# Sums of the second product shared by VectorE and GpSimd, gates split around the copy of P5, bo added in attention

**Trace summary.** One profiled execution on the slowest core, in us unless ns is written; L12 is line 12 of the kernel. 1 busy time (PEld: TensorE's weight loads), 2 busy tenths in 40 slices (PEclk: granted clock), 3 DMA queues, 4 the chain that ended last, 5 costly groups with the idle time before them and its releaser, 6 DMA issues.

```text
span 2739.8 us, 60684 instructions
## 1 busy us (share of the span) xinstructions
PE 2441.2 (89%) x21010; PEld 2277.1 (83%) x21010; DVE 1659.9 (61%) x2851; ACT 1331.4 (49%) x3663; POOL 1985.6 (72%) x1856
## 2 busy tenths in 40 slices
PE   4999999999999996678888888889799988898987
PEld 3888888888888885678888888889788888898886
DVE  4877777777777765645445445445655554555544
ACT  2666666666666665444444444444433333333332
POOL 3777777777777775754454454455889999999998
PEclk8999999999999998899999999999899999999998
DMA  7444444444444431322222222223534343443432
GB/s 214 135 143 129 136 138 126 133 148 130 130 146 129 129 110 59 112 101 101 100 108 100 100 108 100 100 108 116 173 124 139 126 134 122 125 143 122 134 126 93
DMA packets 252139, 338.89 MB, mean 124 GB/s; under 512 B 24448, under 2 KB 165888, under 8 KB 251904
## 3 DMA queue, kind: packets, MB, share of 16 engines
q1 hardware_dynamic: 251904, 336.00, 37.4%
HBM read 235.03 MB, written 100.93 MB: 123 GB/s over the span
## 4 chain that ended last, share of the span: by engine, by line
POOL 28%; issue 16%; PE 6%; DVE 5%; ACT 3%; POOLq 1%; DVEq 0%; DMA 0%; SPq 0%; ACTq 0%
POOL gu L161 8%; POOL gbuf L161 6%; POOL rd L1143 3%; POOL r L193 3%; POOL hTf L161 3%; PE up L1358 2%; POOL gu L1101 2%; PE up L1360 2%; PE up L1359 2%; POOL gu L1100 1%; ACT gu L1178 1%; DVE r L212 1%; POOL part_u L1143 1%; POOL part_p L1143 1%; DVE gu L1263 1%
## 5 line engine op out<-in xcount | busy, mean ns | idle before, releaser
L1358 PE MATMUL up<-T,wc 128*128 128x256 f32 x1792 | 528.0, 295 | 126.6 <-ACT p1c L1165 74.1
L1360 PE MATMUL up<-T,wc 128*128 128x256 f32 x1792 | 513.7, 287 | 0.0
L1359 PE MATMUL up<-T,wc 128*128 128x256 f32 x1792 | 512.1, 286 | 0.0
L1358 PEld LDWEIGHTS up<-T,wc 128*128 128x128 f32 x1792 | 346.4, 193 | 146.3 <-ACT p1c L1165 81.1
L617 POOL TENSOR_TENSOR s<-s,rinv 128x512 f32<-128x512 f32 x256 | 266.3, 1041 | 240.8 <-DVE rinv L747 240.5
L1358 PE MATMUL up<-wc,gs 128*128 128x256 f32 x1280 | 373.2, 292 | 33.8 <-DVE gs L1327 33.7
L674 ACT ACTIVATE s<-s,nmx 128x128 f32<-128x128 f32 x1024 | 395.9, 393 | 8.1 <-issue 5.3
L1359 PE MATMUL up<-wc,gs 128*128 128x256 f32 x1280 | 366.0, 286 | 0.0
L1360 PE MATMUL up<-wc,gs 128*128 128x256 f32 x1280 | 365.3, 285 | 0.0
L1359 PEld LDWEIGHTS up<-T,wc 128*128 128x128 f32 x1792 | 347.4, 194 | 0.0
L1360 PEld LDWEIGHTS up<-T,wc 128*128 128x128 f32 x1792 | 344.7, 192 | 0.0
(11 more groups left out here) (177 smaller groups left out, 6926.2 us busy)
## 6 DMA issues: line engine op xcount, KB each, us to landing
bias<-in_bias SPq DMA_DIRECT2D x128, 512.0 KB, 5.4
gated<-gu SPq DMA_DIRECT2D x128, 512.0 KB, 2.6
adab<-ada_rows SPq DMA_DIRECT2D x64, 512.0 KB, 5.3
gbuf<-gated SPq DMA_DIRECT2D x64, 512.0 KB, 3.6
gu<-gated SPq DMA_DIRECT2D x64, 512.0 KB, 3.6
xin<-in_x SPq DMA_DIRECT2D x32, 512.0 KB, 4.4
resid<-rout SPq DMA_DIRECT2D x64, 256.0 KB, 2.0
r<-resid SPq DMA_DIRECT2D x16, 1024.0 KB, 6.0
```

The source lines that it names most:

```text
L1358: pe.matmul(out_ap, sh, mh, start=start, stop=False)
L1359: pe.matmul(out_ap, sh, ml, start=False, stop=False)
L1360: return pe.matmul(out_ap, sl, mh, start=False, stop=stop)
```

**Old kernel.**

- time, median of 3: 2739.57 us (2738.11 to 2740.08)
- the profiled execution's own time: 2741.64 us
- its span in the trace: 2739.8 us
- mean granted TensorE clock: 0.963
- TensorE matmul busy: 2441.2 us (89%)
- VectorE busy: 1659.9 us (61%)
- ScalarE busy: 1331.4 us (49%)
- GpSimd busy: 1985.6 us (72%)

**Computes.**

```python
x = _ln(src) * (1.0 + scale) + shift
...
probs = softmax(where(src_mask, -inf, q @ k.T / sqrt(32) + attention_bias))
x = x + (ctx @ Wo + bo)
h = _ln(x) * g2 + beta2
ff = _gelu2(h @ W1 + b1) @ W2 + b2       # _gelu2(x) = x * sigmoid(1.702 * x)
return x + ff
```

**Change tried.**

- In down, the first two of the four sums of a unit are done by VectorE and the other two by GpSimd; the last of GpSimd's waits for VectorE's. They are done three units ahead instead of two. `s_third` is a new semaphore, waited for by ScalarE.
- In up, the gate of a unit is issued as two parts with the copy of P5 of the next unit between them. Transposes, copies, sums and splits of the next group's rows are moved to other units, and its statistics and normalization to the end of the group before.
- bo is added to each batch in attention by VectorE, in front of the store, instead of on GpSimd in up. The first group's rows go into a tile of their own and are loaded and normalized up to three pairs of batches earlier; there are four tiles in place of three for the raw columns of W1.
- After the last unit, VectorE does four and GpSimd four of the eight final additions, instead of GpSimd all eight.

```diff
     def load(self, sp, n):
         at_least(sp, self.xt_done, n * 4)
-        sp.dma_start(self.r[:, :, :], self.rows[:, bass.ds(n * self.NB, self.NB), :]).then_inc(self.r_in, DMA)
-
-    def add_bo(self, pool, n, b):
-        at_least(pool, self.r_in, (n + 1) * DMA)
-        pool.tensor_tensor(self.r[:, b, :], self.r[:, b, :], self.bo_bc[:, :], ALU.add).then_inc(self.bo_added, 1)
...
     def statistics(self, dve, n, b):
-        at_least(dve, self.bo_added, n * self.NB + (b + 1))
-        dve.bn_stats(self.st[:, b, :], self.r[:, b, :]).then_inc(self.bn_done, 1)
+        at_least(dve, self.r_in, (n + 1) * DMA)
+        dve.bn_stats(self.st[:, b, :], self.of(n)[:, b, :]).then_inc(self.bn_done, 1)
...
     def load(self, sp, m):
-        if m < self.units:
+        if 4 <= m < self.units:
...
             def load_first_group():
-                sp.wait_ge(v_done, B)
                 for b in range(2):
                     sp.wait_ge(r_out[b], second.NB // 2 * DMA)
+                sp.wait_ge(wo_split, 1)
                 second.load(sp, 0)
-                sp.dma_start(second.bo_bc[:, :], d["bo"].rearrange("(a f) -> a f", a=1).to_broadcast([P, DM])).then_inc(second.bo_in, DMA)
-                sp.wait_ge(wo_split, 1)
-                weights.load(sp, 0)
...
+                if on.ahead == 3:
+                    sp.wait_ge(v_done, B)
+                    weights.load(sp, 0)
...
+                if on.ahead == 2:
+                    second.root(pool, 0)
                 if on.tail and b == 0:
-                    pool.wait_ge(second.bo_in, DMA)
-                    for m in range(second.NB):
-                        second.add_bo(pool, 0, m)
-                    second.root(pool, 0)
-                if on.tail and b == 1:
-                    weights.sums(pool, 0)
                     second.sums(pool, 0, 0)
                 if on.last:
                     second.sums(pool, 0, 1)
+                    weights.sums(pool, 0)
...
                 dve.tensor_tensor(rout[:, b, :], psD[0][:, :], norm.xres[:, slot, b, :], ALU.add).then_inc(r_ready, 1)
+                at_least(dve, r_ready, t + 1)
+                dve.tensor_tensor(rout[:, b, :], rout[:, b, :], bo_bc[:, :], ALU.add).then_inc(bo_added, 1)
...
         def turns_at(first):
-            return (3, 5) if first else (2, 4)
+            return (2, 4) if first else (0, 3)
+
+        def copies_at(first):
+            return ((3, 3), (7, 7)) if first else ((0, 1), (4, 4))
 
         def sums_at(first):
-            return (4, 7) if first else (3, 5)
+            return (4, 7) if first else (1, 4)
 
         def highs_at(first):
-            return (5, 7) if first else (3, 5)
+            return ((5, 5), (7, 7)) if first else ((2, 2), (5, 5))
+
+        def lows_at(first):
+            return (6, 7) if first else (3, 6)
...
-                if first and j == 0:
-                    for b in range(NB):
-                        norm.add_bo(pool, n + 1, b)
-                if has(n, 1):
-                    if j == first:
-                        norm.root(pool, n + 1)
-                    if j in sums_at(first):
-                        norm.sums(pool, n + 1, sums_at(first).index(j))
-                if has(n, 2) and j == 6 + first:
-                    for b in range(NB):
-                        norm.add_bo(pool, n + 2, b)
+                if first and j == 1:
+                    norm.root(pool, n + 1)
+                if has(n, 1) and j in sums_at(first):
+                    norm.sums(pool, n + 1, sums_at(first).index(j))
+                if has(n, 2) and j == (7 if first else 6):
+                    norm.root(pool, n + 2)
...
             def before_down():
                 c22_u4(K - 1, 3)
-                sums(0, 0)
+                third(0, 0)
                 weights.sums(pool, 2 * J - 1)
                 pool.wait_ge(b2_in, DMA)
-                pool.tensor_tensor(bb[:, :], bb[:, :], b2_bc[:, :], ALU.add).then_inc(bb_ready, 1)
-                pool.wait_ge(bb_ready, 1)
                 pool.tensor_tensor(bb[:, H:], bb[:, H:], bb[:, 0:H], ALU.subtract).then_inc(bb_ready, 1)
-                sums(1, 1)
-
-            def sums(k, s):
+                third(1, 1)
+                third(2, 2)
+
+            def third(k, s):
+
                 at_least(pool, g_in[s], (k - s) // 4 * DMA + DMA)
-                combine(pool, gbuf[s], A_TYPE, s_part, k, s_sums)
+                pool.tensor_tensor(gbuf[s][:, 6, :], gbuf[s][:, 1, :], gbuf[s][:, 0, :], ALU.subtract).then_inc(s_third, 1)
...
+                at_least(pool, s_sums, k + 1)
+                pool.tensor_tensor(gbuf[s][:, 7, :], gbuf[s][:, 2, :], gbuf[s][:, 5, :], ALU.subtract).then_inc(s_third, 1)
...
-                if has(n, 1) or j + 2 < J:
-                    sums(n * J + (j + 2), (j + 2) % 4)
+                if has(n, 1) or j + 3 < J:
+                    third(n * J + (j + 3), (j + 3) % 4)
...
+            r11, r12, r21, r22 = quarters(LAST % 2)
+            for m, (to, by) in enumerate(((r11, c1), (r11, e2), (r21, u3d), (r21, e4))):
+                at_least(pool, drained, LAST * 5 + 3)
+                at_least(pool, copied, LAST * 2 + 2)
+                at_least(pool, last_pool, m)
+                pool.tensor_tensor(to, to, by, ALU.add).then_inc(last_pool, 1)
...
+            def gate_first(k, j, s):
 
                 at_least(act, c11_ready, k + 1)
                 at_least(act, c12_ready, k + 1)
                 act.activation(gu[:, s, 0:2, :], gu[:, s, 0:2, :], ACT.Gelu_apprx_sigmoid, bias=b1_c[:, j:j + 1]).then_inc(g1_done, 1)
+
+            def gate_second(k, j, s):
                 at_least(act, c21_ready, k + 1)
                 act.activation(gu[:, s, 2:4, :], gu[:, s, 2:4, :], ACT.Gelu_apprx_sigmoid,
                                bias=b1_c[:, J + j:J + j + 1]).then_inc(g2_done, 1)
 
             def up(n, j, u, first):
-                k = n * J + j
+                k, begun = n * J + j, not (first and j == 0)
                 copy_p1(k)
-                if not (first and j == 0):
-                    gate(k - 1, (j - 1) % J, (j - 1) % 4)
+                if begun:
+                    gate_first(k - 1, (j - 1) % J, (j - 1) % 4)
                 copy_p5(k)
+                if begun:
+                    gate_second(k - 1, (j - 1) % J, (j - 1) % 4)
                 if has(n, 1):
-                    if j in sums_at(first):
+                    for e in range(2):
                         for half in range(2):
-                            norm.copy(act, n + 1, sums_at(first).index(j), half)
+                            if copies_at(first)[e][half] == j:
...
+                at_least(act, s_third, 2 * k + 2)
                 act.activation(gs[s % 2][:, 0, COMBINED, :], gbuf[s][:, 4:8, :], ACT.Copy).then_inc(s_hi, 1)
...
             def early(n, j, u, first):
                 if has(n, 1):
-                    if j == first:
-                        norm.statistics(dve, n + 1, 2)
-                    if j == 1 + first:
-                        norm.normalize(dve, n + 1, 0)
-                        norm.normalize(dve, n + 1, 1)
-                    if j == highs_at(first)[0] + 1:
+                    if j == lows_at(first)[0]:
                         norm.low(dve, n + 1, 1 - u, 0, 0)
-                    if not first and j == highs_at(first)[1] + 1:
+                    if not first and j == lows_at(first)[1]:
                         norm.low(dve, n + 1, 1 - u, 1, 0)
-                if has(n, 2) and j == 7:
-                    norm.statistics(dve, n + 2, 0)
+                if has(n, 2):
+                    if j == (6 if first else 5):
+                        norm.statistics(dve, n + 2, 0)
+                    if j == (7 if first else 6):
+                        norm.statistics(dve, n + 2, 2)
+                        norm.statistics(dve, n + 2, 3)
+                    if j == 7 and not first:
+                        norm.normalize(dve, n + 2, 0)
+                        norm.normalize(dve, n + 2, 1)
 
             def late(n, j, u, first):
                 if first and j == 0:
-                    for b in range(2):
+                    for b in range(NB):
                         norm.statistics(dve, n + 1, b)
+                    norm.spread(dve, n + 1)
+                if first and j == 1:
+                    for b in range(NB):
+                        norm.normalize(dve, n + 1, b)
                 if has(n, 1):
-                    if j == first:
-                        norm.statistics(dve, n + 1, 3)
-                        norm.spread(dve, n + 1)
-                    if j == 1 + first:
-                        norm.normalize(dve, n + 1, 2)
-                        norm.normalize(dve, n + 1, 3)
-                    if j == highs_at(first)[0] + 1:
+                    if j == lows_at(first)[0]:
                         norm.low(dve, n + 1, 1 - u, 0, 1)
-                    if not first and j == highs_at(first)[1] + 1:
+                    if not first and j == lows_at(first)[1]:
```

(116 more changed lines are left out.)

65 lines of the change are left out of this document (35 added, 30 removed).

**Predicted.** GpSimd was taken to set the second product's pace. From 2740 us, 105 (second product), 70 (first product) and 10 (hand-over and end) came off and 10 (attention) was added: 2565 us, 8 in 10 between 2515 and 2620 us.

**Effect.** Faster: a run takes 4.8% less time than it did.

The changed kernel takes 2607.78 us (2606.71 to 2609.52, 4 runs) against 2739.61 us: a ratio of 0.952 with a 95% interval of 0.9504 to 0.9537, 132 us less. The forecast was 2565 us with 2515 to 2620 us. The profiled execution took 2605.5 us at a mean granted clock of 0.982, before 2739.8 us at 0.963.

The account below looks back on a forecast made before the run.

Parts of the forecast that it names:

- The second product, forecast 105 us: Second product: moving two of GpSimd's four sums to VectorE cuts a unit from 6.03 to about 5.2 us, saving some 105 us.
- The first product, forecast 70 us: First product: copies, sums and splits in different units and bo's additions off GpSimd save 70 of TensorE's 126.6 us idle.
- Attention, forecast 10 us longer: Attention: VectorE's 64 additions of bo are 45 to 100 us of work, of which 10 us lengthen the kernel.
- Most of it should hide: Attention: most of VectorE's 45 to 100 us of bo additions should hide, VectorE being busy 773 of 1,040 us.
- strongest way to a slower kernel: bo's addition delays 64 batches by 1.6 us (102 us), second-product units stay 6 us: about 2762 us; chance of slower 0.03.
- Hand-over and end, forecast 10 us less: Last additions shared by two engines and the feed-forward's first unit prepared earlier: about 10 us less together.

**Why the prediction held in the whole, and where its terms were off.**

The time came out at 2607.8 us where 2565 us was forecast: the direction and the range of 2515 to 2620 us held, and the saving was 132 us in place of 175 us. Against the forecast, the second product missed by 7.7 us, the first by 19.4 us and the addition of bo by 26.0 us; hand-over and end came out 12.4 us better and hid a part of that. The main cause of the measured gain is the second product: it lost 97.3 us of the 134.3 us between the two profiled spans, because GpSimd was relieved of two of its four sums a unit and the sums are made three units ahead instead of two. With all four sums put back on GpSimd alone the kernel took 2670.3 us and this stage with the end 60.7 us more; with the lead alone put back to two units it took 2643.8 us and the stage 34.8 us more.

- **The second product, forecast 105 us, measured 97.3 us.** The forecast took GpSimd's work as the pace, and a unit to go from 6.03 us to 5.2 us and not to 4.9 us, because VectorE and GpSimd hinder each other. The unit came out at 5.23 us. GpSimd did set the pace: with all four sums back on it, it was busy for 531 of 540 us. But that the size fitted is partly luck, as the account lacked the lead: the forecast gave everything to the shared sums, and a good third of the gain needs the third unit of lead. With sharing and two units of lead a unit took 5.50 us on average (4,120 matmuls in 540 us). Inside a group, a chain through VectorE, GpSimd, ScalarE and VectorE again is 5.14 us long there and sets the unit. Three units ahead, GpSimd's last sum still waits for VectorE's (61.7 us in 640 us), but apart from 4.0 us at the start of the stage TensorE no longer waits for the operands of a unit (33.7 us before).
- **What is left in the second product.** Inside a group, in the stretch read (around 2205 us), a unit takes TensorE's own 4.93 us, so the average of 5.23 us is not every unit's, as the forecast had it, but comes from the ends of the groups. At a group's end VectorE has 3.4 us more to do (five drains of 0.68 us), while it is already busy for 530.5 of 540 us, and TensorE waits up to 2.2 us for the first drain (24.0 us in all, 48.5 us before). That VectorE's load is the cause of this rest is argued from these rows and not shown. A lighter VectorE alone does not remove it: with all four sums on GpSimd it was busy for 304 of 540 us, and TensorE waited 45.5 us for the same drain. There the drain, at 2199.53 us for one, stood in VectorE's queue behind a remainder (its subtraction for the low parts) that had itself waited 3.11 us for ScalarE's rounding.
- **The clock rose with it.** Its mean in the second product was 0.95 before and is 0.99 now. Before, TensorE's longest waits at a group's end were followed by a stretch at a lower granted clock, as here, where it had waited 3.48 us before its matmul of 2147.68 us. The kernel before in stretches of 6 us:

```profile
2144.00:2150.00 6.00, 2.52 (x13) 2.32 (x12) 4.36 (x6) 3.82 (x5) 4.22 (x5) 0.69 0.31 99
2150.00:2156.00 6.00, 6.00 (x41) 6.00 (x41) 3.36 (x3) 0.65 (x1) 5.42 (x5) 0.74 0.27 68
2156.00:2162.00 6.00, 6.00 (x54) 6.00 (x53) 4.53 (x3) 2.10 (x3) 5.92 (x6) 1.00 0.71 227
```

  From 2148 to 2152 us it is 0.50. The mean of 0.74 in the middle row (x41 against x54 matmuls) is a mixture of the two levels, 1.2 and 2.4 GHz. An estimate from the means: a tenth of 640 us at the lower level costs 32 us of work, and 0.99 over 540 us costs about 5 us. The forecast did not have this term. How much of it is time of the kernel is not shown: before, GpSimd was busy for 598 of the 640 us, so TensorE's slower stretches could hide behind GpSimd's work. The 97.3 us contain whatever it gave.
- **The first product, forecast 70 us, measured 50.6 us.** This term was too large. The forecast took off nearly all of the 74.1 us for which TensorE waited for the copy of P1. That wait did fall, but 22.2 us of it stayed, 10.1 us of these before 1200 us, at the start of the stage. The mechanism was right: with ScalarE's rounding alone moved back into the unit of GpSimd's sums the kernel took 2640.2 us, 32.3 us more in this stage, and TensorE waited 80.4 us for that copy. And a wait that had been hidden behind it came forward: TensorE now waits 27.1 us for the sum of P4 (16.0 us before). GpSimd's four sums of the next rows stand ahead of its additions of P5, and the sum of P4 needs the first of these. In GpSimd's timeline of the changed kernel:

```profile
1403.08 2.94 POOL L161 TENSOR_TENSOR hTf<-hTf 128x256 f32<-128x256 f32 x4 [5.92 <-ACT hTf L231]
1405.98 0.74 POOL L1109 TENSOR_TENSOR gu<-gu,p5c 128x256 f32<-128x256 f32 x1
```

  ScalarE started its next gate behind that copy of P5 at 1401.37 us, so the addition of line 1109 could have started over 4 us before 1405.98 us, but GpSimd first waited for ScalarE's copies of the rows and formed their four sums. The waits for P5's copy fell from 17.6 to 1.4 us. The gates split around that copy are the likely reason, but they were not undone in a run of their own, nor was bo put back on GpSimd, so the 18.3 us of the 50.6 us that the rounding does not explain are not shared out. The three waits, for the copies of P1 and P5 and for the sum of P4, together fell by 57.0 us, 6.4 us more than the stage.
- **Attention, forecast 10 us longer, measured 36.0 us for the addition of bo.** This is the step that failed: "Most of it should hide". It was argued from the shares of busy time (VectorE 773 of 1,040 us), but what counts is what stands behind the addition in VectorE's queue. The addition itself took 1.08 us, below the 1.6 us reckoned with. With it left out the kernel took 2575.2 us and attention was 36.0 us shorter. With the addition moved to just ahead of the split of the context, and the store issued after the loads, it took 2582.8 us and attention was 28.0 us shorter, although the addition itself then took 1168 ns in place of 1080 ns. (With the store left ahead of the loads it took 2632.0 us: the store waits for the later addition, and the loads of bias and mask stand behind the store in SyncE's queue.) The forecast's strongest way to a slower kernel named this place, at 102 us; it cost about a third of that.
- **Hand-over and end, forecast 10 us less, measured 22.4 us less.** Without the addition of bo the first product starts 16.8 us earlier than before, and the last matmul lies 5.6 us nearer to the end. This hid half of bo's price: attention and hand-over together are only 19.2 us longer.

VectorE and GpSimd hinder each other by the whole instruction. In the changed kernel VectorE's first sum of 256 columns took 1.52 us at 2202.45 us, while GpSimd's addition ran to 2203.68 us; its second sum, of the same size, took 0.42 us at 2218.05 us, where GpSimd stood idle:

```profile
2202.45 1.52 DVE L1355 TENSOR_TENSOR gu<-gu 128x256 f32<-128x256 f32 x1
...
2218.05 0.42 DVE L1357 TENSOR_TENSOR gu<-gu 128x256 f32<-128x256 f32 x1
```

and GpSimd's addition:

```profile
2201.40 2.28 POOL L1149 TENSOR_TENSOR rd<-rd,part_p 128x512 f32<-128x512 f32 x1
```

The Trainium skill, page "SBUF — State Buffer", section "SBUF: two separate sides", states a rule for this: a VectorE operation with two SBUF inputs and a GpSimd operation that reads SBUF take a shared port pair as an exclusive lock, and whichever starts second stands still until the first is done. The trace agrees, as far as the rough ends of GpSimd's spans allow: VectorE's sum started 1.23 us before GpSimd's addition ended and was itself over 0.29 us after it.

**What to carry to other kernels.**

Before work is put on an engine that is "only 74% busy", look at what waits behind the chosen place in its queue: the same addition cost 36 us of attention ahead of the scores and 8 us behind them. An operation that ends in a store also moves everything that the store's queue issues behind it. Where work of one unit is shared between engines, lengthen the lead together with it, since every handing over lengthens the chain of the unit; and when a wait is taken away, read which wait stood behind it, as the stage gains only the difference.

**What was not expected of the hardware.**

An addition on VectorE whose inputs both lie in SBUF has no one price: 256 columns took 0.42 us beside an idle GpSimd and 1.21 to 1.44 us on average (line 1355) in the second product, and GpSimd's additions of 512 columns that add a partial result to the output tile (`rd<-rd,part_p`) went from 1.29 to 2.25 us there. Moving 2.1 us of sums a unit from GpSimd to VectorE took GpSimd's busy time per unit only from 5.63 to 4.39 us, and added 2.0 us to VectorE's (3.16 to 5.14 us).
